# Embedding bags: 12 tables wholly by counting, indices loaded six bags to a partition

## The diff under test

All 24 halves of tables 0 to 11 are dense, and 16 slots (tables 12 to 15) are gathered. A slot is summed in another half: `ceil((66 g + 22) / 41)` in place of `ceil((29 g + 16) / 22)`, at most the number of halves. The second half's bags overlap the first's by four, so that `dense_sum` holds 512 columns a table. The dense indices are loaded with six consecutive bags on a partition; each is split into its low seven bits and the rest, both exact in bf16, and turned by bf16 matmuls against a shifted identity. The indices of tables 0 and 1 are prepared first, those of the others after the first one-hots. The first one-hots are made and weighed in two pieces. The wait for all indices moves from the head of `half` into its first counting burst.

```diff
-    NH = 2 * TD - 1
+    NH = 2 * TD
+    HALF_AT = (0, B - BH)
+    SHARED = 64 * 2 * F
+    FIRST = 6
     def slot_sums_in(u):
-        return [g for g in range(NG) if min(-(-(29 * g + 16) // 22), NH) == u]
+        return [g for g in range(NG) if min(-(-(66 * g + 22) // 41), NH) == u]
...
+            for h in range(2):
+                sp.dma_start(idx_y[64 * h:64 * h + 64, :, :],
+                             bags[h * (B - SHARED):h * (B - SHARED) + SHARED, 0:TD * J].rearrange("(y r) c -> y r c", r=R6)
+                             ).then_inc(idx_landed, 16)
...
-            for n in range(BT):
-                for r in range(R6_DVE):
-                    c = 64 * (r // F) + J * (r % F)
-                    nc.vector.tensor_scalar(spread[:, n, :, c:c + J], idx_in[...], residue[:, n, r:r + 1], None, ALU.mult)
+            def spread_indices(i):
+                t0, t1, _ = INDEX_PARTS[i]
+                c = slice(t0 * J, t1 * J)
+                nc.vector.tensor_scalar(idx_low[:, :, c], idx_y[:, :, c], 2 ** LOW - 1, None,
+                                        ALU.bitwise_and).then_inc(low_made, 1)
+                dve.wait_ge(low_made, i + 1)
+                for g in range(2):
+                    nc.vector.tensor_tensor(
+                        spread[:, 0, t0:t1, 64 * g:64 * g + F * J].rearrange("p t (f j) -> p f t j", f=F),
+                        idx_y[:, F * g:F * g + F, c].rearrange("p f (t j) -> p f t j", j=J),
+                        idx_low[:, F * g:F * g + F, c].rearrange("p f (t j) -> p f t j", j=J),
+                        ALU.subtract).then_inc(spread_made, 1)
+            spread_indices(0)
...
-            one_hots(0, 0)
+            first_one_hots()
             for t in range(TD + 2, T):
                 gather_indices(t)
+            for i in (1, 2):
+                spread_indices(i)
             split(0, 0)
...
             def turn_indices(i):
                 t0, t1, bank = INDEX_PARTS[i]
+                pe.wait_ge(spread_made, 4 * i + 4)
                 for t in range(t0, t1):
                     at = (t - t0) * 2 * YP
-                    for n in range(BT):
-                        hb, i = n // (BT // 2), n % (BT // 2)
-                        last = nc.tensor.matmul(bank[:, at + hb * YP:at + (hb + 1) * YP], spread[:, n, t, :],
-                                                choose_y[:, n, :], start=(i == 0), stop=(i == BT // 2 - 1))
+                    for k in range(2):
+                        last = nc.tensor.matmul(bank[:, at:at + 2 * YP].rearrange("p (h y) -> p h y", h=2), spread[:, k, t, :],
+                                                chosen, start=(k == 0), stop=(k == 1))
             turn_indices(0)
-            turn_indices(1)
...
                 pe.wait_ge(half_kept, 2 * t + hb + 1)
                 pe.sem_inc(pe_gate, 1)
-                pe.wait_ge(index_h_made, len(INDEX_PARTS))
-                pe.sem_inc(pe_gate, 1)
                 def count_burst(b):
                     if following is not None:
+                        if b == 0 and hb == 0:
+                            pe.wait_ge(index_h_made, len(INDEX_PARTS))
+                            pe.sem_inc(pe_gate, 1)
...
             for s in range(STEPS):
                 count(0, 0, s)
+            turn_indices(1)
             turn_indices(2)
```

More of the change, by code:

```diff
@@ L42, in embedding_bags_mlp @@
     TU = TD // 2
-    NH = 2 * TD - 1
+    NH = 2 * TD
     C = (T - TD) // 2
-    BH0 = B // 2
     XB = BT // 2 * (2 * TD - NH)
@@ L69, in embedding_bags_mlp @@
     assert 2 * D == P and BT == 4 and C == 2 and (T - TD) % 2 == 0 and NH in (2 * TD - 1, 2 * TD) and TD % 2 == 0 and NP * PC == CH and PC % 2 == 0
-    assert J < 32 and F * J <= 60 and BS * CH <= 512 and BH <= 512 and BH >= BH0 and 5 * 2 * YP <= 512
+    assert J < 32 and F * J <= 60 and BS * CH <= 512 and BH <= 512 and B >= BH and 5 * 2 * YP <= 512
     assert (TD - 1) * V + CH * P <= T * V and V * T < 2 ** 24
     assert STEPS == 3 * BANKS and NP == 7
-    R6_DVE = 4
     QSHIFT = 10
@@ L79, in embedding_bags_mlp @@
     R6 = 2 * F
-    MUL6, SHIFT6 = 10923, 16
-    assert all(b // R6 == b * MUL6 >> SHIFT6 for b in range(BH0)) and R6 == 6
+    LOW = 7
+    YC = (0, (HALF_AT[1] - (B - SHARED)) // R6 + 64)
+    assert B - SHARED >= 0 and (HALF_AT[1] - (B - SHARED)) % R6 == 0 and YC[1] + Y == P and V <= 2 ** (LOW + 8)
     emb_rows = emb.rearrange("t v d -> (t v) d")
@@ L123, in embedding_bags_mlp @@
         part_sum = sb("part_sum", [P, 2, BH], F32)
-        dense_sum = sb("dense_sum", [P, TD // 2 * 2 * BH], F32)
+        dense_sum = sb("dense_sum", [P, TU * B], F32)
         rows = sb("rows", [P, SLOTS, J, D], F32)
@@ L131, in embedding_bags_mlp @@
         identity = sb("identity", [P, P], F32)
-        idx_in = sb("idx_in", [P, BT, T * J], I32)
+        choose_y = sb("choose_y", [P, 2 * YC[1]], BF16)
+        idx_in = sb("idx_in", [P, BT, (T - TG0) * J], I32)
+        idx_y = sb("idx_y", [P, R6, TD * J], I32)
         idx_rows = sb("idx_rows", [P, T - TG0, BT, J], I32)
@@ L136, in embedding_bags_mlp @@
         part_f = sb("part_f", [P, 4], F32)
[L137 to L140, removed]
         n_no = sb("n_no", [P, P], F32)
-        choose_y = sb("choose_y", [P, BT, YP], F32)
         w1 = sb("w1", [P, M0, H1], F32)
@@ L149, in embedding_bags_mlp @@
         y = sb("y", [1, B], F32)
-        NS = BT * TD * P
-        spread = counts[1][:].rearrange("p h x -> p (h x)").bitcast(F32)[:, 0:NS].rearrange(
-            "p (n t c) -> p n t c", n=BT, t=TD)
+        late_counts = counts[1][:].rearrange("p h x -> p (h x)")
+        NL, NS = R6 * TD * J, TD * P
+        idx_low = late_counts[:, 0:NL].rearrange("p (r n) -> p r n", r=R6)
+        spread = late_counts[:, NL:NL + NS].bitcast(BF16).rearrange("p (k t c) -> p k t c", k=2, t=TD)
         NI = 5 * 2 * YP
@@ L158, in embedding_bags_mlp @@
         int_a, int_q = steps_q[:, 0:NI], steps_q[:, NI:2 * NI]
-        assert NS <= X * CH and 2 * NI <= TU * 2 * BH
+        assert NL + NS <= X * CH and 2 * NI <= TU * B
         late = counts[1 - (NH - 1) % 2][:].rearrange("p h x -> p (h x)").bitcast(F32)
@@ L195, in embedding_bags_mlp @@
         dve_step = sem("dve_step")
-        choice_made = sem("choice_made")
+        choose_made = sem("choose_made")
+        low_made = sem("low_made")
+        first_onehot_h_made = sem("first_onehot_h_made")
+        first_onehot_h_weighed = sem("first_onehot_h_weighed")
+        first_onehot_q_made = sem("first_onehot_q_made")
         spread_made = sem("spread_made")
@@ L236, in _ @@
         def _(sp):
-            for tables, arrived in ((slice(TD * J, T * J), gather_idx_landed), (slice(0, TD * J), idx_landed)):
-                sp.dma_start(idx_in[:, :, tables],
-                             r_idx.rearrange("(n p) t j -> p n (t j)", p=P)[:, :, tables]).then_inc(arrived, 16)
+            bags = r_idx.rearrange("b t j -> b (t j)")
+            sp.dma_start(idx_in[:], bags[:, TG0 * J:T * J].rearrange("(n p) c -> p n c", p=P)).then_inc(gather_idx_landed, 16)
+            for h in range(2):
+                sp.dma_start(idx_y[64 * h:64 * h + 64, :, :],
+                             bags[h * (B - SHARED):h * (B - SHARED) + SHARED, 0:TD * J].rearrange("(y r) c -> y r c", r=R6)
+                             ).then_inc(idx_landed, 16)
             def load_piece(t, k):
@@ L278, in _ @@
         def _(pool):
-            nc.gpsimd.iota(bag_no[:, 0, :].rearrange("p (h n) -> p h n", h=2), [[0, 2], [P, BT // 2]], base=0,
-                           channel_multiplier=1).then_inc(numbers_made, 1)
+            nc.gpsimd.memset(choose_y[:], 0.0).then_inc(zeroed, 1)
             nc.gpsimd.iota(part_no[:, 0:1], [[0, 1]], base=0, channel_multiplier=1).then_inc(numbers_made, 1)
-            nc.gpsimd.iota(y_no[:], [[1, YP]], base=0, channel_multiplier=0,
-                           allow_small_or_imprecise_dtypes=True).then_inc(numbers_made, 1)
             nc.gpsimd.iota(n_no[:], [[1, P]], base=0, channel_multiplier=0,
                            allow_small_or_imprecise_dtypes=True).then_inc(numbers_made, 1)
-            for g in range(2):
-                nc.gpsimd.memset(spread[:, :, :, 64 * g + F * J:64 * g + 64], 0.0).then_inc(pads_zeroed, 1)
+            nc.gpsimd.memset(spread.rearrange("p k t (g c) -> p (k t) g c", g=2)[:, :, :, F * J:64], 0.0).then_inc(pads_zeroed, 1)
+            pool.wait_ge(zeroed, 1)
+            nc.gpsimd.affine_select(out=choose_y[:], in_=choose_y[:], compare_op=ALU.not_equal, fill=1.0,
+                                    base=0, pattern=[[-1, 2 * YC[1]]], channel_multiplier=1).then_inc(choose_made, 1)
             nc.gpsimd.memset(identity[:], 0.0).then_inc(zeroed, 1)
-            pool.wait_ge(zeroed, 1)
+            pool.wait_ge(zeroed, 2)
             nc.gpsimd.affine_select(out=identity[:], in_=identity[:], compare_op=ALU.not_equal, fill=1.0,
@@ L306, in _ @@
         def _(dve):
[L308 to L320, removed]
-            for n in range(BT):
```

(98 more changed lines are left out.)

## The computation

```python
# r_idx [512,16,20] int32 in 0..12499, emb [16,12500,64] f32, W0 [1024,512], W1 [512,256], W2 [256,1]
pooled = jax.vmap(lambda w, i: w[i].mean(axis=1), in_axes=(0, 1), out_axes=1)(emb, idx)
cat = pooled.reshape(B, -1)
h = jax.nn.relu(cat @ W0 + b0)
h = jax.nn.relu(h @ W1 + b1)
out = (h @ W2 + b2)[:, 0]
```

## Where the time went without the edit

| | before |
|---|---|
| median of 3 runs | 611.51 us (611.51 to 611.92) |
| the profiled execution: its time, its span | 614.21 us, 612.4 us |
| TensorE busy (matmul) | 551.7 us, 90% |
| VectorE, ScalarE busy | 446.1 us, 406.6 us |
| GpSimd busy | 472.7 us, 360 indirect DMAs of 1,309 ns |
| VectorE idle until gathered rows landed | 73.0 us in 6 waits |
| granted TensorE clock, mean | 0.961 of full |

### Its profile

The page is one execution under the profiler, slowest core; times in us unless marked ns, Lnnn a source line. Parts: engine busy times, 40 slices in busy tenths (PEclk is TensorE's granted clock), DMA queues, the critical chain, the costliest instruction groups (busy, mean ns, idle before and its releaser), DMA issues.

```text
span 612.4 us, 16380 instructions
## 1 busy us (share of the span) xinstructions
PE 551.7 (90%) x6686; PEld 425.3 (69%) x6686; DVE 446.1 (73%) x444; ACT 406.6 (66%) x511; POOL 472.7 (77%) x372
## 2 busy tenths in 40 slices
PE   3859999999999999999999995999795999969658
PEld 3747777777787877787778874778674778745223
DVE  5885689699799798897997956997782898451020
ACT  3765788788789697887886873886682797520002
POOL 6887888888788888887887887888887888777710
PEclk9999999999999999999999996999988899979969
DMA  6231424343323334242332332333331243651100
GB/s 184 51 107 28 138 56 123 92 108 108 86 77 107 81 81 137 77 127 71 101 109 81 79 107 58 105 107 84 79 105 28 78 110 115 158 116 26 27 8 1
DMA packets 27371, 53.94 MB, mean 88 GB/s; under 512 B 8787, under 2 KB 9811, under 8 KB 27348
## 3 DMA queue, kind: packets, MB, share of 16 engines
q1 hardware_dynamic: 15828, 41.82, 21.9%
q0 software_dynamic: 11520, 11.82, 10.1%
HBM read 53.61 MB, written 0.00 MB: 88 GB/s over the span
## 4 chain that ended last, share of the span: by engine, by line
POOL 46%; PE 19%; DVE 16%; issue 14%; ACT 3%; DMA 1%; POOLq 0%; SPq 0%; DVEq 0%; ACTq 0%
POOL rows L300 46%; PE ps_sum L697 9%; PE ps_sum L707 4%; DVE rest L381 3%; DVE onehot_h L400 3%; DVE counts L411 3%; DVE onehot_q L402 2%; PE ps_count L665 2%; PE ps_count L766 2%; ACT onehot_h L535 2%; DVE lo L386 1%; PE ps_sum L794 1%; DVE counts L341 1%; DVE bag_rows L456 1%; DMA idx_in<-in_r_idx 1%
## 5 line engine op out<-in xcount | busy, mean ns | idle before, releaser
L300 POOL DMA_INDIRECT rows<-in_L_rec_emb,idx_rows x360 | 471.1, 1309 | 111.2 <-issue 109.1
L697 PE MATMUL ps_sum<-counts,hi_mid 128*128 128x258 fp8e3 x2254 | 286.6, 282 | 13.0 <-DVE index_h L369 7.4
L697 PEld LDWEIGHTS ps_sum<-counts,hi_mid 128*128 128x128 bf16 x2254 | 212.5, 98 | 80.0 <-issue 33.4
L553 ACT ACTIVATE counts<-ps_count 128x490 int32<-128x490 f32 (+1 forms) x276 | 158.2, 686 | 51.1 <-PE ps_count L665 44.9
L707 PE MATMUL ps_sum<-counts,lo 128*64 128x258 fp8e3 x2254 | 157.1, 289 | 0.0
L707 PEld LDWEIGHTS ps_sum<-counts,lo 128*64 128x64 bf16 x2254 | 123.3, 112 | 18.8 <-issue 6.1
L411 DVE CAST counts<-ps_count 128x490 int32<-128x490 f32 x138 | 83.1, 646 | 55.8 <-PE ps_count L665 50.3
L545 ACT ACTIVATE hi_mid<-rest 128x896 bf16<-128x896 bf16 x84 | 80.3, 956 | 54.3 <-DVE rest L381 54.1
L535 ACT ACTIVATE onehot_h<-onehot_h,worth 128x4312 bf16<-128x4312 bf16 x23 | 89.5, 3889 | 29.7 <-DVE onehot_h L400 29.7
L386 DVE TENSOR_TENSOR lo<-rest 128x896 bf16<-128x896 f32 x84 | 91.7, 1092 | 2.9
L381 DVE TENSOR_TENSOR rest<-values 128x896 f32<-128x896 f32 x84 | 91.1, 1084 | 0.7
(11 more groups left out here) (50 smaller groups left out, 92.3 us busy)
## 6 DMA issues: line engine op xcount, KB each, us to landing
values<-in_L_rec_emb SPq DMA_DIRECT2D x84, 448.0 KB, 4.2
rows<-in_L_rec_emb,idx_rows POOLq DMA_INDIRECT x360
counts<-in_L_rec_W SPq DMA_DIRECT2D x2, 768.0 KB, 10.0
w<-in_L_rec_W SPq DMA_DIRECT2D x1, 512.0 KB
counts<-in_L_rec_W SPq DMA_DIRECT2D x1, 512.0 KB, 13.4
idx_in<-in_r_idx SPq DMA_DIRECT2D x1, 480.0 KB, 3.8
idx_in<-in_r_idx SPq DMA_DIRECT2D x1, 160.0 KB, 2.5
bias<-in_L_rec_b SPq DMA_DIRECT2D x1, 2.0 KB
```

Source lines behind the costliest of these rows:

```text
L300: nc.gpsimd.indirect_dma_start(rows[:, g % SLOTS, j, :], None, emb_rows, bass.IndirectOffsetOnAxis(ap=idx_rows[:, t - TG0, n, j:j + 1].bit ...
L553: last = nc.scalar.activation(counts[hb][:, :, 2 * s * BS + g:2 * (s * BS + n) - 1 + g:2], count_bank(t, hb, s)[g][:, 0:n * CH].rearrange( ...
L697: nc.tensor.matmul(ps_sum[hb][:, 0:BH], hi_mid[:, k, c, :, :].rearrange("p a d -> p (a d)"), count_bytes[hb][:, k * PC + c, 0:F, :], start ...
```

## A guess before measuring

Two chains were taken to meet at the end: GpSimd's gathers with VectorE's slot sums, and TensorE with its half tables. −28 −14 −2 −5 +20 = −29 gave 583 us, range 577 to 592.

## On the chip

The kernel now needs 4.6% less time.

| | before | after |
|---|---|---|
| median time | 611.71 us (611.51 to 615.54, 4 runs) | 583.89 us (583.17 to 585.76, 4 runs) |
| ratio | | 0.9536, 95% interval 0.9492 to 0.9579 |
| profiled execution: its time, its span | 614.21 us, 612.4 us | 583.99 us, 582.2 us |
| TensorE busy | 551.7 us, 90% | 542.2 us, 93% |
| GpSimd's row loads | 360 of 1,309 ns | 320 of 1,358 ns |

What follows compares the result with a forecast made beforehand.

Steps and rivals of the forecast that it cites:

- waits inside the halves: In the dense halves, VectorE stands waiting for gathered rows before slot sums; removing this was to save about 28 us.
- one more half: The added dense half costs 21 us, less about 1 us because the last one counts nothing: +20 us.
- index preparation: At setting up, shorter index spreading and waiting, net about 3 us, plus 1.8 us for the first piece: 5 us saved.
- layers, no longer waiting for the last slot: At the end, 14 us idle before the last split slot and about 2 us at a low clock go away.
- The gathers' end: GpSimd's row loads were to end near 525 us, each slot sum coming over 30 us after its rows land.
- the price of the 40 dropped loads: On GpSimd, dropping 40 row loads was to save 65 us, at 1.61 us each, load plus gap.
- The strongest way to a slower end: Halves keep their old mean of 22.2 us for a lasting reason, not slot waits: 614 us; slower given 0.04.

## Looking back

### Why the prediction was right

The forecast was 583 us; the time is 583.89 us. That it came within 1 us is in part luck: two of its steps missed by 4 and by 2 us, in opposite ways. The main cause is the one it named: VectorE did the slot sums at fixed places of its program, stood there until the gathered rows had landed, and TensorE, waiting for counts and table pieces from VectorE, stood behind it. VectorE's 73.0 us of such waits went to none. Moving 40 row loads into one more dense half and moving the slot sums later were both needed: with the sums later alone the kernel took 611.59 us (ratio 0.9980), with the new division but the sums at their old places 615.80 us (1.0033), and with the two together but the old index preparation 587.52 us (0.9576).

The sum can be read off the traces by the start of the first dense layer (557.21 before) and what follows it. Each step is a difference between single executions:

| step | forecast | measured |
|---|---|---|
| waits inside the halves | −28 | −32.0 (557.21 to 525.25 with the sums later alone) |
| one more half | +20 | +20.4 (525.25 to 545.67 with the division too) |
| index preparation | −5 | −3.0 (545.67 to 542.64 with all) |
| layers, no longer waiting for the last slot | −16 | −15.6 (from the first layer's start to the end of the span: 55.2 to 39.6 us) |
| all | −29 | −30.2 (span 612.4 to 582.2) |

**The halves' waiting was sized too small.** It was taken as the difference between the real end and 23 halves of 21.0 us. That puts the first layer's start without waits near 529, where the run with the sums later alone has 525.25. In that run the last half, which makes no counts for a next one, takes 18.3 us (505.96 to 524.26) in place of 21.0, which is most of it. The forecast allowed 1 us for that, and only in the price of the extra half.

**The index preparation was sized too large,** and here a step failed. It was to give 3 us by an earlier end of the wait for the indices, with a second load costing 0.5 us in it, plus 1.8 us because the first piece is summed ahead of that wait. The indices landed at 7.75 in place of 5.09, 2.7 us later. They come as two loads of 360 KB, in which 256 of the 512 bags stand twice, in place of one of 480 KB; that this is the reason was not tested. So VectorE's first table piece began only 1.9 us earlier (18.52 for 20.44). TensorE's wait ended 2.2 us earlier (42.75 for 44.92 with the old preparation), and the first piece, now summed ahead of it, gave another 3.1 us, as its 14 matmuls took 3.17 us and not the 1.8 of the forecast. So by the first counting burst the gain was 5.3 us (42.75 for 48.02). But by the second half's stretch of 42 matmuls only 3.0 us were left (67.65 for 70.68). With the old preparation the first piece stood behind TensorE's wait of 7.35 us, and what followed was nearly at full speed. The 14 matmuls take 3.17 us also in the trace of the kernel before at 545.76, at a granted clock of 0.50, and 1.84 us elsewhere; but for the first piece the granted clock reads 1.00 in both kernels, so that it ran at the low clock is read from its length alone. In the changed kernel that piece runs ahead of the wait, as slowly, and TensorE then idles 11.2 us and meets the low clock, 0.50 from 36 to 48 us: the burst, the 14 and the 42 matmuls behind the wait took 1.41, 1.72 and 6.45 us against 1.17, 1.01 and 5.15. With needless matmuls put ahead, which cut the idle time to 6.8 and 2.8 us, the 42 took 5.81 and 5.42 us. The granted clock in the 18 us from 42 us on, for none, 120 and 230 needless matmuls (three runs, same columns: stretch, length, busy time of PE, PEld, DVE, ACT, POOL with counts, clock, DMA share, GB/s):

```profile
42.00:60.00 18.00, 17.25 (x221) 13.44 (x222) 11.16 (x14) 11.72 (x19) 14.03 (x14) 0.82 0.19 41
```

```profile
42.00:60.00 18.00, 16.94 (x224) 13.37 (x225) 11.76 (x15) 12.27 (x19) 14.34 (x13) 0.85 0.23 48
```

```profile
42.00:60.00 18.00, 17.08 (x229) 13.60 (x230) 12.26 (x14) 12.20 (x19) 14.34 (x13) 0.91 0.23 61
```

TensorE has two levels, 1.2 and 2.4 GHz, and these means say how much of the stretch was granted at the lower. The Trainium skill, "TensorE: Matmul & The Clock Gate", section "What's actually happening", has the low level as the default that activity releases; the three traces agree, at 0.82, 0.85 and 0.91. Of the 5.3 us saved by the end of the wait, 2.3 us were thus given back behind it (0.2, 0.7 and 1.3 us in the three groups).

**The gathers' end was forecast 10 us too early, without harm.** The forecast had the row loads over near 525 us and each sum over 30 us behind its rows. They were over at 535.7 us. The sums began 34 to 60 us behind the last load of their slot, but the last one only 9 us, at 545.0. The step that failed is the price of the 40 dropped loads: 65 us, at the average of all 360 with the gap behind each (1.61 us), which would even give an end near 520. In the kernel before, the 320th load ended at 532.07 and the 360th at 584.70, so the last 40 took 52.6 us, 1.32 us each (its timeline, GpSimd):

```profile
531.12 0.95 POOL L300 DMA_INDIRECT rows<-in_L_rec_emb,idx_rows  x1 [0.30 <-issue]
...
583.76 0.94 POOL L300 DMA_INDIRECT rows<-in_L_rec_emb,idx_rows  x1 [0.30 <-issue]
```

They were the cheap ones: 49 loads behind 520 us, where VectorE has little left to do, took 1,033 ns on average, and those between 50 and 520 us took 1,362 ns. That is most of why the average rose from 1,309 to 1,358 ns when 40 were dropped. VectorE's standing still for gathered rows had no part in it: with the sums later alone there was none before 525 us, and the 320th load ended at 531.91, against 532.07 in the kernel before, which had stood still for 27.7 us by then. In the traces with 24 halves it ended about 3 us later, at 534.75 to 535.70, whether VectorE waited for rows (34.1 us, with the sums at their old places: 535.14) or not. It cost nothing here, but the early end is also the miss in the forecast of the test with the old slot places, 603 to 610 us for the measured 615.80.

**The preparation by itself** is worth 3.0 us by the traces where the halves set the end (3.6 us between the medians 587.52 and 583.89, whose ratios to the kernel before overlap in their intervals), and 1.1 us (0.9977, 0.9964 to 0.9990) where the gathers do. Of its parts the first one-hots in two pieces were not tried alone. The trace has TensorE counting for 1.0 us from 12.50 us and then idle for 7.97 us, as VectorE copies the first counts out only at 20.65, which speaks for little; that is read, not shown.

The strongest way to a slower end that the prediction named was that the halves keep their old mean of 22.2 us for another reason than these waits, which gave 614 us. They did not: in the changed kernel one table stood 41.2 to 42.2 us behind another up to the last one, so that a half took about 21 us. With the slot sums at their old places the kernel came near that time, 615.80 us, but by VectorE's waits for gathered rows, 34.1 us of them.

### What to carry to other kernels

When an engine works through a fixed program and one of its steps waits for a slow producer, that wait is paid by every consumer of its other products; place the step by when the producer delivers, or move work off the producer, and check whether both are needed. Two conditions that meet at one end hide each other: the later sums alone gave 0.2%, the new division alone (with the new preparation) cost 0.3%, and the two together, with the old preparation, gave 4.2%. When work is taken off a producer, price it by the pieces that go away: here these were the last ones, issued while the others had little to do, and cheaper than the average.

### What the runs showed of the hardware

**A row load whose issue begins inside one of VectorE's comparisons takes over twice as long.** The changed kernel's timeline, VectorE, then GpSimd in the same microseconds:

```profile
246.57 2.38 DVE L389 TENSOR_TENSOR onehot_h<-number,index_h 128x4312 bf16<-128x4312 bf16 x1
248.86 3.08 DVE L389 TENSOR_TENSOR onehot_q<-number,index_q 128x5632 bf16<-128x5632 bf16 x1
```

```profile
245.02 0.94 POOL L306 DMA_INDIRECT rows<-in_L_rec_emb,idx_rows  x1 [0.30 <-issue]
246.26 0.94 POOL L306 DMA_INDIRECT rows<-in_L_rec_emb,idx_rows  x1 [0.30 <-issue]
247.51 2.25 POOL L306 DMA_INDIRECT rows<-in_L_rec_emb,idx_rows  x1 [0.30 <-issue]
250.07 2.69 POOL L306 DMA_INDIRECT rows<-in_L_rec_emb,idx_rows  x1 [0.30 <-issue]
```

Alone it is 0.94 us (the last 50 loads of the run with the sums later alone: 944 ns on average). The load at 246.26 began 0.3 us ahead of a comparison and stayed at 0.94 us. The two of 2.25 and 2.69 us each end 0.8 us behind the comparison in which they began (249.76 behind 248.94, 252.76 behind 251.94). The Trainium skill, "SBUF — State Buffer", section "SBUF: two separate sides", has the pair of ports that VectorE and GpSimd share as an exclusive lock, taken also by a VectorE operation with two SBUF inputs against a GpSimd operation that reads SBUF. The two long loads agree with it, as each ended only behind the comparison in which it began; that the lock is the cause was not tested by itself.

**The clock's price in the middle of a kernel:** behind 11.2 us of idle time the granted clock read 0.50 until 48 us into the span, and of the matmuls that followed a stretch of 42 took 1.3 us longer (6.45 for 5.15). With 2.8 us of idle time they were still 0.3 us longer.
